# One transpose for both quads' maxima, a filter by two products, group sums by one product, last convolutions with the high parts first, and the last weights' steps ten slots later

## The chip, the core and the metric

The kernel runs on one core of a Trainium2 chip. The metric is device time in microseconds (us), the median of several executions of the whole program. Engines: PE is TensorE, DVE is VectorE, ACT is ScalarE, POOL is GpSimd, SP issues the DMAs.

## What is computed

Four blocks follow each other on x of shape (16, 128, 16, 16) in f32. Cut to what matters here:

```python
def reference(x, ...):
    x = L0(x)   # channel attention per image: softmax(max(E) - E) @ q, E = q q^T; SE gate mixes x and the result
    x = L1(x)   # 1x1 reduce, 3x3 depthwise, BN, relu; fft2; head attention on the spectrum, and
                # fwm = ifft2(fft_feat * fft2(gate * xr)); 1x1 over both; + x
    x = L2(x)   # group norm (32 groups), q k v, 8 heads of 16 channels, softmax over 256 keys, projection, + x
    x = L3(x)   # q, k, v = conv3x3(x); softmax over the 16 images m of q_n . k_m; layer norm; relu; conv3x3; + x
    return x
```

In L1 the gate is one number per channel, so fwm is the inverse transform of gate times the squared spectrum: with the real spectrum kept as two rows of coefficients a and b, it needs a*a, b*b and a*b, each times a matrix of cosines or sines.

## The kernel before

**Tiling.** The 16 images go as 8 pairs (j = 0 to 7, two images m = 0 and 1). Channels or pixels lie on the 128 partitions. A pair's program is a row of 24 slots (`slots`): in slot s each engine does what tables name for it (`PE_SLOTS`, `ACT_SLOTS`, `DVE_SLOTS`, `POOL_SLOTS`). During pair j the slots hold the attention of L2 for pair j, the steps of L1 for pair j+1 (`late`), those of L0 for pair j+2 (`early`), and the convolutions of L3 for pair j-1 (`cj`; the units stand in `CONV_NOW`, `CONV_NEXT`, `CONV_LAST`). Pairs 2 to 5 run in a loop; 0, 1, 6 and 7 are written out. A prologue does the first pair's L0 and L1. Each engine runs its own program strictly in order; semaphores join them. In pairs 0 and 1, where convolutions are missing, PE multiplies ones (`keep_busy`, L1316).

**High and low parts.** A product in f32 accuracy is done as three fast products: high weights times high input, high times low (the rest after rounding), low times high. The convolutions (`product`, L1296 to L1298) do so in units of three, 12 units for each pair and output.

**Maxima.** Each head's scores (L1474) are reduced to a negative row maximum (`row_max`, L1068), one column per head in `nmax2`, one tile of 128 columns for each of the two quads (four heads each). `maxima_t` (L1520) transposes 2 quads x 2 halves, twice a pair. `join_max` (L1061) puts the transposed maxima into spare rows of q, and `ones_rows` (L671) put a one into the matching row of k, so that the transposed scores (`scores_t_pair`, L1509 and L1511) come out with the maximum already taken off, for the exponentials on ACT (L796, `prob`).

**Filter and group sums.** POOL makes `b_signed`, the squares and `a_times_b` (L568 to L571, slot 8); PE multiplies the three by cosines and sines (`filt`, L1393 to L1395, slot 12). The group norm's sums are two products of four columns (`gsum`, L1414 and L1415, slot 17), copied by DVE (L1020).

**Last weights.** The weights of the last convolution are mixed on POOL (`mix_weights`, L542 to L546), halved and rounded on ACT (`split_weights`, L654 to L659), and their low part taken on POOL (`weights_low`, L551 and L554). Slots (7, 5), (7, 7) and (7, 13) hold these steps.

**Last stage.** After the layer norm's factors (`factors`, L1225 to L1229), for each pair i*2+s: ACT applies them (L884), DVE makes four mixtures of neighbouring pixels (`make_windows`, L452 to L457), ACT rounds them (L891), POOL takes the low part (`low_half`, L635; for the first pair DVE does, L1242), PE convolves (12 units into two banks, g = 0 and 1), DVE joins the four partial sums with the input (`last_join`, L1257 to L1266), SP stores. There are two sets of buffers, s = 0 and 1. Ahead of it PE has 34 products of ones (`BUSY_NORM`).

**Constants.** All small matrices come in two DMAs from one array, `SMALL`.

## Time and profile before

| | us |
|---|---|
| median of 3 runs | 474.79 |
| lowest to highest | 474.03 to 476.42 |
| the profiled execution, its own time | 475.27 |
| its span, first to last instruction | 473.5 |
| PE busy | 444.0 |
| DVE busy | 342.1 |
| ACT busy | 254.5 |
| POOL busy | 125.4 |

How to read it: the span is what one core needs from its first to its last instruction. A matmul is pipelined, so that its own duration (281 ns) is longer than the step from one to the next; the chain of waits, which gives each piece of time to what ended last there, shows the step. An f32 product by the exact path is recorded twice (x2).

### The profile page before, as it was taken

The numbers are of one execution on the slowest core, as the hardware profiler recorded it, in microseconds if no ns is written. First come the engines' busy times: TensorE is split into PE (matmuls) and PEld (weight loads), VectorE is DVE, ScalarE is ACT, GpSimd is POOL, SyncE is SP. The second block draws the span as 40 slices with busy tenths as digits, with TensorE's granted clock in tenths as the row PEclk, the third lists the DMA queues.
The fourth block names the chain that finished last, engine by engine and source line by source line (L and its number), as shares of the span: only waits on it lengthen the run. The fifth ranks groups of instructions, "written<-read, shape, count | busy, mean of one in ns | idle before, by whom it ended". The sixth has DMA issues, their size and how long they took to land.

```text
span 473.5 us, 10624 instructions
## 1 busy us (share of the span) xinstructions
PE 444.0 (94%) x3792; PEld 368.3 (78%) x3792; DVE 342.1 (72%) x907; ACT 254.5 (54%) x607; POOL 125.4 (26%) x154
## 2 busy tenths in 40 slices
PE   8898999799999999999999999999968999988995
PEld 7676876667787788778778877778756899888995
DVE  1467666976897798789878878996585353775995
ACT  4525846664756456566556555564554521585550
POOL 6114910351022112211210320121052011524662
PEclk9899999999999999999999999999997999998998
DMA  7120200021010001001100000000000000005111
GB/s 285 47 73 2 72 24 1 2 75 44 1 46 24 1 1 44 22 0 29 33 5 0 22 0 0 1 24 1 1 22 1 2 24 1 1 1 177 46 66 66
DMA packets 10639, 15.28 MB, mean 32 GB/s; under 512 B 624, under 2 KB 8944, under 8 KB 10480
## 3 DMA queue, kind: packets, MB, share of 16 engines
q1 hardware_dynamic: 10608, 14.86, 9.6%
q8 instruction: 20, 0.33, 0.3%
q14 instruction: 11, 0.09, 0.1%
HBM read 10.66 MB, written 4.19 MB: 31 GB/s over the span
## 4 chain that ended last, share of the span: by engine, by line
PE 70%; DVE 16%; ACT 7%; issue 4%; DMA 1%; POOL 1%; DVEq 0%; ACTq 0%; POOLq 0%
PE bank L1296 9%; PE bank L1297 8%; PE bank L1298 8%; PE bank L1533 5%; PE bank L1316 4%; PE bank L1511 4%; PE bank L1474 3%; DVE nmax L1068 2%; PE bank L1509 2%; PE bank L1563 2%; PE bank L1326 2%; PE bank L1520 2%; PE bank L1548 2%; PE bank L1434 2%; DMA x_t<-x_px 1%
## 5 line engine op out<-in xcount | busy, mean ns | idle before, releaser
L1296 PE MATMUL bank<-win,w_hi 128*128 128x256 f32 x360 | 108.5, 301 | 2.3 <-POOL win L635 1.2
L796 ACT ACTIVATE prob<-bank 128x512 f32<-128x512 f32 x128 | 69.6, 597 | 59.0 <-PE bank L1509 58.5
L1297 PE MATMUL bank<-win,w_hi 128*128 128x256 f32 x360 | 101.2, 281 | 0.0
L1298 PE MATMUL bank<-win,w_lo 128*128 128x256 f32 x360 | 101.1, 281 | 0.0
L1068 DVE TENSOR_REDUCE nmax<-bank 128x2 f32<-128x512 f32 x128 | 84.0, 684 | 14.7 <-PE bank L1474 14.6
L1296 PEld LDWEIGHTS bank<-win,w_hi 128*128 128x128 f32 x360 | 67.8, 188 | 6.8 <-POOL win L635 1.8
L1297 PEld LDWEIGHTS bank<-win,w_hi 128*128 128x128 f32 x360 | 68.0, 189 | 0.2
L1298 PEld LDWEIGHTS bank<-win,w_lo 128*128 128x128 f32 x360 | 67.8, 188 | 0.0
L587 POOL TENSOR_TENSOR first<-first 128x256 f32<-128x256 f32 x24 | 17.5, 731 | 141.6 <-ACT first L686 141.6
L1316 PE MATMUL bank<-ones_r 128*128 128x256 f32 x246 | 45.4, 321 | 1.1 <-DVE ones_r L904 1.1
L1511 PE MATMUL bank<-qk 32*128 32x256 f32 x256 | 40.5, 334 | 2.2 <-DVE q_max L1061 2.0
L1316 PEld LDWEIGHTS bank<-ones_r 128*128 128x128 f32 x246 | 36.1, 209 | 4.4 <-DVE ones_r L904 1.1
L1533 PE MATMUL bank<-prob,v_t 128*32 128x256 f32 x512 | 35.1, 393 | 0.0
L1509 PE MATMUL bank<-q_max,qk 32*128 32x256 f32 x256 | 33.6, 279 | 0.0
L1511 PEld LDWEIGHTS bank<-qk 32*128 32x128 f32 x256 | 24.3, 186 | 11.1 <-issue 5.1
L1474 PE MATMUL bank<-qk 32*128 32x256 f32 x256 | 24.7, 332 | 7.8 <-ACT prob L796 3.8
L960 DVE SCALAR_TENSOR_TENSOR even<-red,cst,even 128x256 f32<-128x256 f32 x52 | 27.4, 528 | 1.8
L1474 PEld LDWEIGHTS bank<-qk 32*128 32x128 f32 x256 | 14.9, 186 | 16.6 <-issue 6.0
L1061 DVE SCALAR_TENSOR_TENSOR q_max<-qk,cst,bank 128x256 fp32r<-128x256 f32 x32 | 13.9, 477 | 15.7 <-PE bank L1520 15.7
L1509 PEld LDWEIGHTS bank<-q_max,qk 32*128 32x128 f32 x256 | 24.6, 189 | 0.0
L1533 PEld LDWEIGHTS bank<-prob,v_t 128*32 128x32 f32 x512 | 13.5, 110 | 12.0 <-issue 4.4
L686 ACT ACTIVATE first<-bank 128x512 f32<-128x512 f32 x24 | 14.3, 597 | 14.5 <-PE bank L1298 14.5
(276 smaller groups left out, 970.4 us busy)
## 6 DMA issues: line engine op xcount, KB each, us to landing
x_t<-x_px SPq DMA_DIRECT2D x8, 256.0 KB, 3.2
x_in<-x SPq DMA_DIRECT2D x8, 256.0 KB, 2.8
out<-x_pair SPq DMA_DIRECT2D x8, 256.0 KB, 2.2
q<-out SPq DMA_DIRECT2D x1, 2048.0 KB, 8.3
out<-v SPq DMA_DIRECT2D x8, 256.0 KB, 2.1
w_stage<-convs SPq DMA_DIRECT2D x3, 576.0 KB, 4.2
cst<-small SPq DMA_DIRECT2D x1, 1712.0 KB, 8.8
k<-convs SPq DMA_DIRECT2D x1, 576.0 KB, 4.2
```

The costliest lines, as they stand in the source:

```text
L587: pool.tensor_tensor(first[:, 0, :], first[:, 0, :], first[:, 1, :], ALU.add).then_inc(first_summed, 1)
L796: act.activation(prob[:, x // 4 % 2, x % 4, :, :], bank[ST_BANK[x % 2]][:, :], ACT.Exp, scale=L2_SCALE).then_inc(st_exp, 1)
L960: dve.scalar_tensor_tensor(dwa, tap, wt, dwa, ALU.mult, ALU.add).then_inc(dw_tap, 1)
L1068: dve.tensor_reduce(nmax2[:, m, :, h // 4, col:col + 1], bank[s_bank(n)][:, :].rearrange("p (k s) -> p k s", k=CH), X, ALU.max, negate=Tru ...
L1296: mm(dst, hi, x_hi, start=(row == 0), stop=False)
L1297: mm(dst, hi, x_lo, start=False, stop=False)
L1298: return mm(dst, lo, x_hi, start=False, stop=(row == KH - 1))
L1316: mm(bank[unused][:, 0:HW], ones_r[:, :], ones_r[:, :].unsqueeze(1).to_broadcast([P, 2, P]), start=True, stop=True)
L1474: ins = mm(bank[s_bank(x)][:, k * HW:(k + 1) * HW], q_hl[r, h // 4, m * HW + k * P:m * HW + (k + 1) * P], k_hi[r, h // 4, m * HW:(m + 1) * ...
L1509: ins = mm(dst, k_lo[r, h // 4, key], q_max[r, h // 4, :], start=False, stop=True)
L1511: mm(dst, k_hi[r, h // 4, key], q_hl[r, h // 4, m * HW:(m + 1) * HW], start=True, stop=False)
L1533: ins = mm(bank[O_BANK][a * SLOT:(a + 1) * SLOT, quad * HW:(quad + 1) * HW], v_t[:, m, k, 4 * quad + a, :], prob[:, g % 2, a, k, :], start ...
```

## The change

- `nmax2` keeps one tile for both quads: head h writes column 16 + h // 4 of its 32. One transpose for each half now carries all eight heads, so `maxima_t` has 2 transposes and not 4; both halves of `join_max` read the same bank columns, and `one_row` has two columns, one per quad.
- `filt`: POOL makes a*a + b*b_signed (two squares of 128 columns and an addition) and rewrites two rows of `a_times_b`; PE does two products and not three, and the constant `inv_bb` (256 columns) is gone.
- `gsum`: one product of eight columns; DVE adds the halves in `gvar` (a reduce in place of a copy).
- `last_convs`: all products with the high input of both banks, then those with the low input; in the very last block bank 0 is finished before bank 1. `last_conv` counts each bank, and `last_join` does its first three additions on bank 0 alone. ACT's rounding (`last_split`) comes after the next pair's factors (`last_relu`), and DVE's `factors(1)` ahead of `first_low`.
- The last weights' steps move from slots (7, 5), (7, 7), (7, 13) to (7, 13), (7, 15), (7, 17).

```diff
-MIX_AT, SPLIT_AT, WLOW_AT = {(0, 0): 0, (0, 3): 1, (1, 2): 2, (7, 5): 3}, {(0, 4): 0, (0, 7): 1, (1, 6): 2, (7, 7): 3}, {(0, 6): 0, (0, 9): 1, (1, 9): 2, (7, 13): 3}
+MIX_AT, SPLIT_AT, WLOW_AT = {(0, 0): 0, (0, 3): 1, (1, 2): 2, (7, 13): 3}, {(0, 4): 0, (0, 7): 1, (1, 6): 2, (7, 15): 3}, {(0, 6): 0, (0, 9): 1, (1, 9): 2, (7, 17): 3}
...
-                    pool.tensor_tensor(ab_sq[:, :, :], ab[:, :, :], ab[:, :, :], ALU.mult).then_inc(squares_done, 1)
+                    pool.tensor_tensor(ab_sq[:, 0, :], ab[:, 0, :], ab[:, 0, :], ALU.mult).then_inc(squares_done, 1)
+                    pool.wait_ge(b_signed_done, i + 1)
+                    pool.tensor_tensor(ab_sq[:, 1, :], ab[:, 1, :], b_signed[:, :], ALU.mult).then_inc(squares_done, 1)
                     pool.tensor_tensor(a_times_b[:, :], ab[:, 0, :], ab[:, 1, :], ALU.mult).then_inc(squares_done, 1)
+                    pool.wait_ge(squares_done, 5 * i + 2)
+                    pool.tensor_tensor(ab_sq[:, 0, :], ab_sq[:, 0, :], ab_sq[:, 1, :], ALU.add).then_inc(squares_done, 1)
+                    pool.wait_ge(squares_done, 5 * i + 3)
+                    pool.tensor_tensor(a_times_b[0:2, :], ab[0:2, 1, :], b_signed[0:2, :], ALU.mult).then_inc(squares_done, 1)
...
-                dve.wait_ge(last_conv, 2 * i + s + 1)
+                dve.wait_ge(last_conv, 4 * i + 2 * s + 1)
...
+                dve.wait_ge(last_conv, 4 * i + 2 * s + 2)
                 dve.tensor_tensor(odd, odd, m2, ALU.subtract).then_inc(last_chain, 1)
...
-                    mm(chain_bank(what, i)[:, HW:2 * HW], ab_sq[:, 1, :], c("inv_bb"), start=False, stop=False)
...
-                    mm(bank[1][:, 0:4], c("group"), halves(stats)[:, :, 0, 1:3], start=True, stop=False)
-                    mm(bank[1][:, 0:4], c("group"), halves(stats)[:, :, 1, 1:3], start=False, stop=True).then_inc(gsum_done, 1)
+                    mm(bank[1][:, 0:8].rearrange("p (m e k) -> p m e k", m=2, e=2), c("group"), halves(stats)[:, :, :, 1:3],
+                       start=True, stop=True).then_inc(gsum_done, 1)
...
-                for q in range(QUADS):
-                    for k in range(CH):
-                        o = q * HW + k * P
-                        ins = tr(bank[S_BANK][:, o:o + P], nmax2[:, m, k, q, :], ident)
+                for k in range(CH):
+                    ins = tr(bank[S_BANK][:, k * P:(k + 1) * P], nmax2[:, m, k, :], ident)
...
+            def last_convs(i, s):
+                after(pe, y_done, 4 * i + 2 * s - 2)
+                for g in range(2):
+                    last_high_parts(i, s, g)
+                for g in range(2):
+                    last_low_parts(i, s, g)
```

Three places show what moves. The first is ACT in pair 7: `first_pair` and `w_hi` are the last weights (L654 to L659 before, L660 to L665 after), `win` the windows of pair 6, `prob` the exponentials, `first` a convolution's bank. Before:

```order
L671 ACTIVATE qk<-qk,cst 128x512 x2
L654 ACTIVATE first_pair<-first_pair 128x768
L655 ACTIVATE w_hi<-w_stage 128x768
L659 ACTIVATE w_hi<-first_pair 128x768
L679 ACTIVATE win<-windows 128x4x128
L796 ACTIVATE prob<-bank 128x512 x4
L679 ACTIVATE win<-windows 128x4x128
L796 ACTIVATE prob<-bank 128x512 x2
L759 ACTIVATE o<-bank 128x256
L796 ACTIVATE prob<-bank 128x512 x2
L686 ACTIVATE first<-bank 128x512
```

ACT in the same place after:

```order
L677 ACTIVATE qk<-qk,cst 128x512 x2
L685 ACTIVATE win<-windows 128x4x128
L802 ACTIVATE prob<-bank 128x512 x4
L685 ACTIVATE win<-windows 128x4x128
L802 ACTIVATE prob<-bank 128x512 x2
L765 ACTIVATE o<-bank 128x256
L802 ACTIVATE prob<-bank 128x512 x2
L660 ACTIVATE first_pair<-first_pair 128x768
L661 ACTIVATE w_hi<-w_stage 128x768
L665 ACTIVATE w_hi<-first_pair 128x768
L692 ACTIVATE first<-bank 128x512
```

The three steps on the weights stand behind eight exponentials now, and right ahead of the copy of the convolution's bank.

The second is DVE at the start of the last stage: `la`, `lma`, `lb` are the factors of images 2 to 15, `win` the low part of the first pair's windows, `nmax` (after: `nmax_space`) the second pair's windows. Before:

```order
L456 COPY prob<-x 128x32
L457 TENSOR_TENSOR prob<-x 128x32x7
L1242 TENSOR_TENSOR win<-prob,win 128x2x128 x4
L1225 TENSOR_SCALAR la<-rstd,cst 128x14
L1227 TENSOR_TENSOR lma<-tmv,la 128x14
L1229 TENSOR_SCALAR lb<-lma,cst 128x14
L452 TENSOR_SCALAR nmax<-x 128x32
L453 TENSOR_TENSOR nmax<-x 128x32x7
```

DVE in the same place after:

```order
L456 COPY prob<-x 128x32
L457 TENSOR_TENSOR prob<-x 128x32x7
L1238 TENSOR_SCALAR la<-rstd,cst 128x14
L1240 TENSOR_TENSOR lma<-tmv,la 128x14
L1242 TENSOR_SCALAR lb<-lma,cst 128x14
L1255 TENSOR_TENSOR win<-prob,win 128x2x128 x4
L452 TENSOR_SCALAR nmax_space<-x 128x32
L453 TENSOR_TENSOR nmax_space<-x 128x32x7
```

The factors stand four subtractions earlier.

The third is PE at the end of a block of the last stage's loop and the start of the next, before (`w_hi` and `w_lo` are the weights):

```order
L1296 MATMUL bank<-win,w_hi 128x256
L1297 MATMUL bank<-win,w_hi 128x256
L1298 MATMUL bank<-win,w_lo 128x256
L1769 REGISTER_ALU
L1296 MATMUL bank<-win,w_hi 128x256
L1297 MATMUL bank<-win,w_hi 128x256
L1298 MATMUL bank<-win,w_lo 128x256
```

PE at the end of the last block after, which is the end of its program:

```order
L1785 MATMUL bank<-win,w_hi 128x256 x6
L1783 MATMUL bank<-win,w_hi 128x256
L1784 MATMUL bank<-win,w_lo 128x256
L1783 MATMUL bank<-win,w_hi 128x256
L1784 MATMUL bank<-win,w_lo 128x256
L1783 MATMUL bank<-win,w_hi 128x256
L1784 MATMUL bank<-win,w_lo 128x256
L1783 MATMUL bank<-win,w_hi 128x256
L1784 MATMUL bank<-win,w_lo 128x256
L1783 MATMUL bank<-win,w_hi 128x256
L1784 MATMUL bank<-win,w_lo 128x256
L1783 MATMUL bank<-win,w_hi 128x256
```

Each unit's product with the low input (L1785) has left its unit; six of them close bank 0 before bank 1 begins, and six more close bank 1 behind these rows.

## Rows read from the trace of the kernel before

**Rows 1.** The page: span, and PE's busy time
```profile
span 473.5 us, 10624 instructions
PE 444.0 (94%) x3792; PEld 368.3 (78%) x3792; DVE 342.1 (72%) x907; ACT 254.5 (54%) x607; POOL 125.4 (26%) x154
```

**Rows 2.** Busy in pair 3: PE, PEld, DVE, ACT, POOL; then PE clock, DMA, GB/s
```profile
168.20:211.10 42.90, 42.16 (x384) 33.71 (x386) 35.59 (x96) 25.54 (x64) 7.55 (x11) 1.00 0.06 19
```

**Rows 3.** Chain of waits, pair 3 of the loop (start us, us, what)
```profile
183.51 0.45 PE bank L1520 x4
...
188.16 0.68 DVE nmax L1068
...
193.60 0.38 PE bank L1474 x2
...
201.01 0.22 PE bank L1415 x2
...
205.03 1.00 PE bank L1533 x16
```

**Rows 4.** Chain of waits, pair 0: the filter's third product
```profile
62.20 0.43 PE bank L1395 x2
```

**Rows 5.** Timeline of POOL in pair 3: squares and product
```profile
184.65 0.61 POOL L570 TENSOR_TENSOR att<-xh_ab 128x256 f32<-128x256 f32 x1
185.22 0.45 POOL L571 TENSOR_TENSOR a_times_b<-xh_ab 128x128 f32<-128x128 f32 x1
```

**Rows 6.** Timeline of PE in pairs 1 and 7 (in brackets: idle before, releaser)
```profile
95.92 0.44 PE L1332 MATMUL bank<-cst,att 128*128 128x128 f32 x2 [1.10 <-ACT att L698]
...
355.11 0.58 PE L1474 MATMUL bank<-qk 32*128 32x256 f32 x2 [2.01 <-ACT prob L796]
...
358.72 1.94 PE L1533 MATMUL bank<-prob,v_t 128*32 128x256 f32 x16
...
362.24 0.39 PE L1474 MATMUL bank<-qk 32*128 32x256 f32 x2
```

**Rows 7.** Timeline of ACT in pair 7
```profile
351.26 0.84 ACT L654 ACTIVATE first_pair<-first_pair 128x768 f32<-128x768 f32 x1 [2.57 <-POOL first_pair L546]
...
353.48 0.61 ACT L679 ACTIVATE win<-windows 128x512 fp32r<-128x512 f32 x1
...
364.29 0.60 ACT L686 ACTIVATE first<-bank 128x512 f32<-128x512 f32 x1 [0.18 <-PE bank L1298]
```

**Rows 8.** Busy time by stretch in pair 7 (columns of Rows 2)
```profile
355.00:356.00 1.00, 0.89 (x12) 0.89 (x12) 0.06 (x1) 0.06 (x1) 1.00 (x2) 0.50 0.00 0
```

**Rows 9.** Timeline of PE in the last stage
```profile
426.01 5.80 PE L1316 MATMUL bank<-ones_r 128*128 128x256 f32 x34
431.95 0.39 PE L1296 MATMUL bank<-win,w_hi 128*128 128x256 f32 x1
...
437.65 0.38 PE L1296 MATMUL bank<-win,w_hi 128*128 128x256 f32 x1 [1.17 <-POOL win L635]
...
442.43 0.38 PE L1296 MATMUL bank<-win,w_hi 128*128 128x256 f32 x1 [0.26 <-DVE v L1266]
```

**Rows 10.** Timeline of DVE and POOL in the last stage
```profile
433.03 0.23 DVE L1229 TENSOR_SCALAR lb<-lma,cst 128x14 f32<-128x14 f32 x1
...
434.56 0.39 DVE L453 TENSOR_TENSOR nmax<-x 128x224 f32<-128x224 f32 x1
...
436.18 2.80 POOL L635 TENSOR_TENSOR win<-nmax,win 128x256 fp32r<-128x256 f32 x4 [6.02 <-ACT win L891]
...
438.25 0.99 DVE L453 TENSOR_TENSOR prob<-x 128x224 f32<-128x224 f32 x1
```

**Rows 11.** Timeline of DVE and SP's queue at the end
```profile
468.66 0.42 DVE L1257 TENSOR_TENSOR v<-q,bank 128x256 f32<-128x256 f32 x1 [2.28 <-PE bank L1298]
...
470.93 0.38 SPq L518 DMA_DIRECT2D out<-v  x1
```

**Rows 12.** Timeline of PE in the prologue, waiting for a load
```profile
13.04 1.86 PE L1326 MATMUL bank<-x_t 128*128 128x128 f32 x8 [0.74 <-DMA x_t<-x_px]
```

More of the change, by code:

```diff
@@ L886, in last_inputs, with last_split @@
                                    ACT.Relu, bias=lb[:, bass.ds(n, 1)], scale=la[:, bass.ds(n, 1)]).then_inc(act3_done, 1)
-                after(act, last_conv, 2 * i + s - 1)
+            def last_split(i, s):
+                after(act, last_conv, 4 * i + 2 * s - 2)
                 for h in range(2):
@@ L893, in last_inputs @@
                     ins.then_inc(last_high, 1)
-            last_inputs(0, 0)
-            last_inputs(0, 1)
+            last_relu(0, 0)
+            last_split(0, 0)
+            last_relu(0, 1)
             with act.Fori(1, PAIRS // 2) as i:
-                last_inputs(i, 0)
-                last_inputs(i, 1)
+                last_relu(i, 0)
+                last_split(i - 1, 1)
+                last_relu(i, 1)
+                last_split(i, 0)
+            last_split(PAIRS // 2 - 1, 1)
         @block.vector
@@ L1019, in stage @@
                     dve.wait_ge(gsum_done, i + 1)
-                    dve.tensor_copy(gmv[:, :, :].rearrange("p m k -> p (m k)"), bank[1][:, 0:4]).then_inc(gn_chain, 1)
+                    dve.tensor_reduce(gmv[:, :, :], bank[1][:, 0:8].rearrange("p (m e k) -> p m k e", m=2, e=2), X,
+                                      ALU.add).then_inc(gn_chain, 1)
                     dve.wait_ge(gn_chain, 6 * i + 5)
@@ L1061, in join_max @@
                     dve.scalar_tensor_tensor(q_max[:, q, :], q_hl[:, q, m * HW:(m + 1) * HW].bitcast(F32), c("hi_rows"),
-                                             bank[S_BANK][:, q * HW:(q + 1) * HW], ALU.mult, ALU.add).then_inc(maxt_copied, 1)
+                                             bank[S_BANK][:, 0:HW], ALU.mult, ALU.add).then_inc(maxt_copied, 1)
             def row_max(j, n):
@@ L1269, in _ @@
             last_windows(0, 0)
+            factors(1)
             first_low(0)
             first_low(1)
-            factors(1)
             last_windows(0, 1)
@@ L1763, in _, with last_product, last_high_parts, last_low_parts @@
             keep_busy(BUSY_NORM)
-            def last_convs(i):
-                for s in range(2):
-                    after(pe, y_done, 4 * i + 2 * s - 2)
-                    for g in range(2):
-                        pe.wait_ge(last_low, 4 * i + 2 * s + g + 1)
-                        for k in range(UNITS):
-                            ins = product(3, s, bank[2 * s + g][:, :], g, k)
-                    ins.then_inc(last_conv, 1)
-            last_convs(0)
-            with pe.Fori(1, PAIRS // 2) as i:
-                last_convs(i)
+            def last_product(s, g, k, part):
+                mix, row = 2 * g + k // KH, k % KH
+                o = POS[mix] * KC + row * C
+                x_hi, x_lo = [t[s][:, mix, :, row:row + H, :] for t in (win_hi, win_lo)]
+                dst = bank[2 * s + g][:, k // KH * HW:(k // KH + 1) * HW]
+                if part == "high":
+                    mm(dst, w3_hi[:, o:o + C], x_hi, start=(k == 0), stop=False)
+                    return mm(dst, w3_lo[:, o:o + C], x_hi, start=False, stop=False)
+                return mm(dst, w3_hi[:, o:o + C], x_lo, start=False, stop=(k == UNITS - 1))
+            def last_high_parts(i, s, g):
+                pe.wait_ge(last_high, 4 * i + 2 * s + g + 1)
+                for k in range(UNITS):
+                    last_product(s, g, k, "high")
+            def last_low_parts(i, s, g):
+                pe.wait_ge(last_low, 4 * i + 2 * s + g + 1)
+                for k in range(UNITS):
+                    ins = last_product(s, g, k, "low")
+                ins.then_inc(last_conv, 1)
+            def last_convs(i, s):
[4 more added lines that the diff above has]
+                    last_low_parts(i, s, g)
+            last_convs(0, 0)
+            last_convs(0, 1)
+            with pe.Fori(1, PAIRS // 2 - 1) as i:
+                last_convs(i, 0)
+                last_convs(i, 1)
+            last_convs(PAIRS // 2 - 1, 0)
+            pe.wait_ge(y_done, 2 * PAIRS - 4)
+            for g in range(2):
+                last_high_parts(PAIRS // 2 - 1, 1, g)
+                last_low_parts(PAIRS // 2 - 1, 1, g)
 def constants():
@@ L1804, in constants @@
     t["inv_aa"] = np.array([np.cos(angle(f)) / root for f in half[:2] + pairs])
-    t["inv_bb"] = np.array([np.cos(angle(f)) / root for f in half[2:]] + [-np.cos(angle(f)) / root for f in pairs])
-    t["inv_ab"] = np.array([0 * h for f in half[2:]] + [2 * np.sin(angle(f)) / root for f in pairs])
+    t["inv_ab"] = np.array([(np.cos(angle(g)) - np.cos(angle(f))) / root for f, g in zip(half[:2], half[2:])] +
+                           [2 * np.sin(angle(f)) / root for f in pairs])
     t["sign_b"] = np.where(r < 2, 1.0, -1.0)[:, None]
@@ L1809, in constants @@
     t["hi_rows"] = 1.0 - t["lo_rows"]
-    t["one_row"] = np.where(r % SLOT == DH, 1.0, 0.0)[:, None]
+    t["one_row"] = np.where(r[:, None] % SLOT == DH + np.arange(QUADS)[None, :], 1.0, 0.0)
     col = np.arange(2 * SLOT)
```

22 lines of the change are left out of this document (11 added, 11 removed).

## The prediction, made before the changed kernel was run

> **What bounds the kernel.** I began with the page: PE is busy 444.0 us of a span of 473.5 [rows 1]. A share over the whole program says little, so the busy time by stretch came next. In pair 3, one turn of the loop, PE is busy 42.16 of 42.90 us at a granted clock of 1.00, DVE 35.59, ACT and POOL less [rows 2]. The chain of waits then says whose time it is, place by place: mostly products on PE, but with one stretch of DVE, from its row maximum at 188.16 to the scores that PE starts at 193.60 [rows 3]. A product taken off PE is thus worth its step in the chain where PE is on it, and nothing inside that DVE stretch, where PE only waits a little longer. The timelines of pair 7 and of the last stage show the other kind of loss, PE idle for 2.01, 1.17 and 0.26 us [rows 6, 9].
>
> The profiled execution took 475.27 us, span 473.5 and 1.8 around it. That is 0.48 above the median of 474.79, so I work out what is taken off and subtract it from either.
>
> **Maxima.** Four transposes take 0.45 in the chain [rows 3], 0.11 each. Two fewer save 0.22 at each of 16 places (8 pairs, two images). The addition on DVE behind them reads the same number of columns as before, and waits for the transposes in all places but the first of pair 7, where it has other work ahead. 15 x 0.22 = **3.3 us** (2.2 to 3.5; the low end if every third place has another wait right behind it).
>
> The row has 0.11 us for a transpose with its load of 128 columns. The Trainium skill, page "TensorE: Matmul & The Clock Gate", section "Back-to-back issue gap", states 81 ns as the sustained spacing of such pairs; by it this term would be 15 x 2 x 0.081 = 2.4, an estimate from that page. I keep the row's.
>
> **Group sums.** The second product's 0.22 is on the chain [rows 3]. The one left has eight columns and not four, which a step of this size doesn't show. Eight places (prologue and seven pairs) x 0.22 = **1.8** (1.3 to 1.9). DVE's small reduce for a copy I take at nothing: both are short operations on a few columns, and bound it at 0.1 a pair either way.
>
> **Filter.** The third product is 0.43 in pairs 0 and 1, where it is on the chain [rows 4]. In pairs 2 to 5 it is issued between 188.16 and 193.60, in the stretch that DVE ends: nothing there, but PE's idle time grows by 0.43. Pair 6 may give 0.1. 2 x 0.43 + 0.1 = **0.95** (0.4 to 3.0; the high end if it counts in every pair).
>
> **POOL's part of it.** Before, one operation on 256 columns (0.61) and one on 128 (0.45) [rows 5]. After, three on 128, an addition on 128 and a product on two rows: at a step of some 0.4 each that is five for 2.0, some 1.1 later than before. In the loop POOL's last one then ends near 186.8 and not 185.67, while PE's filter is behind the start of the DVE stretch at 188.16: covered by over a microsecond. In pairs 0 and 1 the low parts of the weights stand right behind on POOL, and DVE's next products wait for them: **-0.3** (0 to -0.8).
>
> **The last weights' steps, pair 7.** Before, ACT stands 2.57 us waiting for POOL's mixture, then does three operations from 351.26 to 353.48, 2.2 us, and only then the windows and the exponentials [rows 7]. PE is idle 2.01 us for the first of these, and its clock falls: 0.50 in the window from 355 [rows 8], where 16 products of values take 1.94 us [rows 6] against 1.00 in pair 3 [rows 3]. At 362.24 the first scores take 0.39 again [rows 6], as at full clock. After, the three operations stand behind eight exponentials. With a full clock throughout I get PE to the point of 362.24 some 2.35 us earlier (0.9 on ACT's exponentials, 0.94 on the values, 0.5 on scores and convolution products at half clock). Something is given back: the three operations now stand right ahead of ACT's copy of the convolution's bank (364.29, idle 0.18 before it [rows 7]); of their 2.2 us most falls where ACT is idle, but I put 0.6 on PE waiting for that copy. And PE will still be idle for over a microsecond twice there, since the chain scores, maxima, exponentials, values is one after another; the clock may fall nonetheless, and then only 0.2 to 0.6 is left. Between 1.75 and 0.4, nearer the first: **1.3** (-0.3 to 2.0).
> The weights' low part on POOL is done four slots later, still far ahead of its first use in the last stage: nothing.
>
> **The start.** The constants shrink by 255 columns of 128 rows, 130 KB. PE waits 0.74 for a load in the prologue [rows 12]; that load is behind the constants. Between 0 and 0.74; I take **0.3**, under the middle, since not all of the queue is constants.
>
> **The last stage.** Before, its first block starts at 431.95, the second at 437.65 after 1.17 idle (POOL's low part), the third at 442.43 after 0.26 (DVE's additions) [rows 9]. A block is 36 products at 0.118 us, 4.3 us with what lies between. After, the first 24 of them need only ACT's rounding, and POOL's low parts have 2.8 us of PE's work as a cover. The start: the 34 products of ones run to 431.8 [rows 9], the inputs' high half is ready before that, so 431.7. Second block: the factors, ready at 433.26 before [rows 10], stand four subtractions earlier, at about 431.75; relu, windows and rounding follow, at 434.85 for their first half, ahead of PE's 436.0. POOL's low parts end near 437.75, where PE needs them at 438.9. Third block from 440.3 and not 442.43: 2.1 gained. The other six blocks take 26.2 us before, 4.37 each; at 4.32, which is PE's own step and also DVE's sum (windows 2.3, additions 2.0), 0.2 more. At the end DVE's six additions take from 468.66 to 470.93, 0.35 to 0.38 each [rows 11]; three are done while PE works on the last bank: 1.1. Sum 2.1 + 0.2 + 1.1 = **3.4** (2.0 to 4.0).
> Against it: POOL's low parts now lie beside DVE's windows. One of these took 0.39 us alone and 0.99 where POOL's operations ran beside it [rows 10]. That is the low end: if DVE's cycle grows by 0.2 in each of seven blocks, 1.4 is gone. The Trainium skill, page "GPSIMD Engine Reference", section "1. Specifications", says that POOL and DVE contend for the memory's interface when a DVE instruction has two inputs there; the two rows point the same way.
>
> **Sum.** 3.3 + 1.8 + 0.95 - 0.3 + 1.3 + 0.3 + 3.4 = 10.75. The profiled execution would take 475.27 - 10.75 = 464.5, the median 474.79 - 10.75 = **464.0 us**, 2.3% less.
>
> **Rivals.**
> 1. The clock. If it falls in pair 7 as before (1.3 becomes 0.3) and the last stage starts later or at half clock (1.5 lost), the time is 464.0 + 2.5 = **466.5**. For it: the idle of 2.01 that went with the fall [rows 6, 8], of which more than one microsecond stays.
> 2. DVE takes over in the loop. Each of its five turns is to shrink by 0.22 x 3 = 0.66. DVE has 35.59 of 42.90 [rows 2], so it isn't full, but if its one stretch at the chain hangs on work that starts by DVE's own earlier steps, the turn stays as it is: 5 x 0.66 = 3.3 lost, **467.3**. Against it: the maxima's and sums' places are on PE with the DVE step behind them [rows 3].
> 3. Slower. In each turn PE's idle time beside the DVE stretch grows by 0.43. If the clock falls there, as at the idle of 2.01, one fall costs up to 3.5 us (7 us from 355 to 362, at half clock), in five turns 17.5: 464.0 + 17.5 = **481.5**. It decides between the idle of 1.10 in pair 1, behind which PE's group of two takes 0.44, and that of 2.01, behind which it takes 0.58 [rows 6]. The idle there would be some 0.5, so this is far.
> 4. More. The filter's 0.43 counts in the loop too, or the clock never falls in pair 7 and nothing is given back: 464.0 - 2.0 - 0.7, about **461.3**.
>
> **Chances.** Forecast 464.0 with its own range of 462 to 466.3: 0.68. Rival 1: 0.13; rival 2: 0.12; rival 3: 0.02; rival 4: 0.05. The range 461.3 to 467.5 takes in rivals 1, 2 and 4 for the most part, and the bounds of the unknown costs. A measurement here can tell about 0.5%, 2.4 us, from no change. Everything but rival 3, and a chance of 0.03 for several small misses together, is faster by more: faster 0.95, same 0.03, slower 0.02.
>
> **What would show it.** Right: two transposes for each image, 0.22 in the chain; one product for the group sums; a loop turn of 42.2 to 42.3 and not 42.90; exponentials in pair 7 from about 353.1 less what was gained before, and no window there with a clock of 0.50; in the last stage no idle of 1.17 before the second block, and only three additions behind PE's last product. Wrong: a turn that shrinks by less than 0.4 (then DVE's stretch has grown); an idle of PE over 1 us before the copy of the convolution's bank in pair 7; DVE's windows at 0.9 each in all blocks of the last stage, with PE waiting for them.

## The result, and the profile after

The changed kernel takes 469.86 us in the median of 13 runs (467.44 to 471.92); the kernel before, run beside it, 476.4 (474.03 to 481.73, 13 runs). The ratio is 0.9861, 95% interval 0.9829 to 0.9894. On the median that the prediction started from, 474.79, that is 468.2 and a gain of 6.6 us, where 10.75 were forecast; both 469.86 and 468.2 lie above the range's upper end of 467.5. By the interval of the ratio the gain is 5.0 to 8.1 us, so 10.75 is clearly missed, the range's edge (7.3) by less than the noise. The direction was right, the sum was not: the prediction is wrong.

The profiled execution took 471.92 us. First its page, the lines that answer to [rows 1]:

```profile
span 470.1 us, 10536 instructions
...
PE 440.0 (94%) x3728; PEld 363.4 (77%) x3728; DVE 343.8 (73%) x907; ACT 254.0 (54%) x607; POOL 133.9 (28%) x178
```

PE has 64 matmuls fewer, POOL 24 instructions more. Now the busy time by stretch (columns as in [rows 2]): one turn of the loop, then three stretches of 2 us in pairs 1, 6 and 7.

```profile
184.36:226.58 42.22, 41.05 (x374) 32.62 (x373) 35.61 (x96) 25.51 (x63) 8.58 (x13) 1.00 0.06 19
98.00:100.00 2.00, 2.00 (x11) 1.55 (x11) 0.66 (x2) 0.55 (x2) 2.00 (x5) 0.50 0.00 0
316.00:318.00 2.00, 2.00 (x21) 1.26 (x24) 1.69 (x4) 1.70 (x5) 0.00 (x0) 0.56 0.00 0
356.00:358.00 2.00, 2.00 (x24) 1.29 (x28) 2.00 (x7) 1.35 (x3) 0.00 (x0) 0.50 0.00 0
```

The turn went from 42.90 [rows 2] to 42.22, as forecast. The granted clock, however, is at its lower level of 1.2 GHz (0.50) not only in pair 7, as before [rows 8], but also in pairs 1 and 6. The chain of waits has the shorter pieces where they were expected, 0.23 for the maxima (0.45 before [rows 3]), and one product for the group sums, without the second one's 0.22:

```profile
184.52 0.23 PE bank L1531 x2
...
201.18 0.39 PE bank L1427 x2
```

The timeline of PE in pair 0 shows what was not forecast, an idle of 0.74 where the kernel before had none. It waits for a row maximum on DVE:

```profile
63.12 0.39 PE L1487 MATMUL bank<-qk 32*128 32x256 f32 x2 [0.74 <-DVE nmax_space L1081]
```

In pair 7 the wait of 2.01 us [rows 6] is 1.24, ACT's exponentials no longer stand behind the weights' steps, but the clock falls all the same (at 355.3 and not 354.7, 1.2 us later as counted from the pair's first maxima), the values take the same 1.94, and there is a new wait of 0.71 for the copy of the convolution's bank. Timeline of PE, then of ACT:

```profile
353.79 0.39 PE L1487 MATMUL bank<-qk 32*128 32x256 f32 x2 [1.24 <-ACT prob L802]
...
355.76 0.58 PE L1487 MATMUL bank<-qk 32*128 32x256 f32 x2 [1.23 <-ACT prob L802]
...
356.92 1.94 PE L1544 MATMUL bank<-prob,v_t 128*32 128x256 f32 x16
...
366.09 0.38 PE L1310 MATMUL bank<-win,w_hi 128*128 128x256 f32 x1 [0.71 <-ACT first L692]
```
```profile
363.24 0.85 ACT L660 ACTIVATE first_pair<-first_pair 128x768 f32<-128x768 f32 x1
363.97 0.84 ACT L661 ACTIVATE w_hi<-w_stage 128x768 fp32r<-128x768 f32 x1
364.71 0.84 ACT L665 ACTIVATE w_hi<-first_pair 128x768 fp32r<-128x768 f32 x1
365.44 0.59 ACT L692 ACTIVATE first<-bank 128x512 f32<-128x512 f32 x1
```

In the last stage the waits of 1.17 and 0.26 [rows 9] have become one of 0.26, and only three additions stand behind PE's end. Timelines of PE and DVE:

```profile
440.31 0.38 PE L1783 MATMUL bank<-win,w_hi 128*128 128x256 f32 x1 [0.26 <-DVE v L1280]
```
```profile
464.79 0.42 DVE L1273 TENSOR_TENSOR v<-v,bank 128x256 f32<-128x256 f32 x1
466.32 0.42 DVE L1276 TENSOR_TENSOR v<-v,bank 128x256 f32<-128x256 f32 x1 [1.11 <-PE bank L1785]
466.65 0.41 DVE L1278 TENSOR_TENSOR v<-v,bank 128x256 f32<-128x256 f32 x1
466.99 0.41 DVE L1280 TENSOR_TENSOR v<-v,bank 128x256 f32<-128x256 f32 x1
```

**How the two executions part.** The starts of the maxima's transposes on PE mark two points in each pair. Against the kernel before, the changed one was ahead by 0.23 us at 52 us, by nothing at 67 (the idle of 0.74), by 0.28 at 96, and behind by 2.12 at 113 (the fall of the clock in pair 1). The loop gave back 0.68 a turn, so that it was ahead by 1.00 at 310, by 0.11 at 324 (the fall in pair 6), by 0.78 at 363, by 0.28 at 366 (the copy), and by 3.33 at DVE's last addition. Before the last stage almost nothing was left of what was counted.

**Reading times here.** One kernel's executions spread by up to 7.7 us, and with it the mean granted clock of an execution, from 0.97 to 0.99 in both kernels: the clock falls at some places in one execution and at others in the next. Over all the executions of the kernels below, a common line fits with 3.2 us for each 0.01 of the mean clock (a least squares fit with one offset for each kernel; 0.7 us is left over). Where a step of a microsecond is to be told, I give beside the median the time that the fit has at a mean clock of 0.985, with about two standard errors: 475.6 (0.2) for the kernel before, 468.4 (0.4) for the changed one. At equal clock the change is thus worth 7.2 us. The mean clock itself is the same in both, 0.981.

### The profile page after: what moved, and what is told of

Read it like the earlier page. It is cut to its first block, busy times and chain, and to the rows that moved or that the text cites. A ratio compares the mean times of both kernels' runs of the same rounds, so it can differ in the third digit from the quotient of the medians.

```text
span 470.1 us, 10536 instructions
## 1 busy us (share of the span) xinstructions
PE 440.0 (94%) x3728; PEld 363.4 (77%) x3728; DVE 343.8 (73%) x907; ACT 254.0 (54%) x607; POOL 133.9 (28%) x178
## 4 chain that ended last, share of the span: by engine, by line
PE 68%; DVE 19%; ACT 7%; issue 4%; DMA 1%; POOL 0%; DVEq 0%; ACTq 0%
PE bank L1310 6%; PE bank L1311 6%; PE bank L1312 6%; PE bank L1544 4%; PE bank L1330 4%; DVE nmax_space L1081 4%; PE bank L1524 4%; PE bank L1487 3%; PE bank L1522 2%; PE bank L1574 2%; PE bank L1783 2%; PE bank L1784 2%; PE bank L1340 2%; PE bank L1785 2%; PE bank L1352 2%
## 5 line engine op out<-in xcount | busy, mean ns | idle before, releaser
L1081 DVE TENSOR_REDUCE nmax_space<-bank 128x2 f32<-128x512 f32 x128 | 83.9, 684 | 14.2 <-PE bank L1487 14.0
L1310 PE MATMUL bank<-win,w_hi 128*128 128x256 f32 x264 | 80.9, 306 | 1.4 <-DVE x_pair L1098 0.7
L1311 PE MATMUL bank<-win,w_hi 128*128 128x256 f32 x264 | 74.3, 281 | 0.0
L1312 PE MATMUL bank<-win,w_lo 128*128 128x256 f32 x264 | 74.2, 281 | 0.0
L1310 PEld LDWEIGHTS bank<-win,w_hi 128*128 128x128 f32 x264 | 49.8, 188 | 5.4 <-issue 1.7
L1311 PEld LDWEIGHTS bank<-win,w_hi 128*128 128x128 f32 x264 | 50.0, 189 | 0.2
L1312 PEld LDWEIGHTS bank<-win,w_lo 128*128 128x128 f32 x264 | 49.7, 188 | 0.0
L1330 PE MATMUL bank<-ones_r 128*128 128x256 f32 x246 | 46.6, 327 | 1.1 <-DVE ones_r L916 1.1
L1524 PE MATMUL bank<-qk 32*128 32x256 f32 x256 | 41.2, 338 | 2.5 <-DVE q_max L1074 2.2
L1487 PE MATMUL bank<-qk 32*128 32x256 f32 x256 | 25.3, 337 | 9.6 <-DVE nmax_space L1081 4.5
L1783 PE MATMUL bank<-win,w_hi 128*128 128x256 f32 x96 | 23.3, 283 | 0.3 <-DVE v L1280 0.3
L1784 PE MATMUL bank<-win,w_lo 128*128 128x256 f32 x96 | 23.2, 282 | 0.0
```

The source lines that it names most:

```text
L1081: dve.tensor_reduce(nmax2[:, m, :, col:col + 1], bank[s_bank(n)][:, :].rearrange("p (k s) -> p k s", k=CH), X, ALU.max, negate=True).then_ ...
L1310: mm(dst, hi, x_hi, start=(row == 0), stop=False)
L1311: mm(dst, hi, x_lo, start=False, stop=False)
L1312: return mm(dst, lo, x_hi, start=False, stop=(row == KH - 1))
L1330: mm(bank[unused][:, 0:HW], ones_r[:, :], ones_r[:, :].unsqueeze(1).to_broadcast([P, 2, P]), start=True, stop=True)
L1487: ins = mm(bank[s_bank(x)][:, k * HW:(k + 1) * HW], q_hl[r, h // 4, m * HW + k * P:m * HW + (k + 1) * P], k_hi[r, h // 4, m * HW:(m + 1) * ...
```

## The experiments

Three causes were open. The first theory: the forecast lost its gain to the clock, which falls at more places. The second: POOL's longer chain, priced at 0.3 us, costs far more. The third: moving the last weights' steps brings nothing. Twelve kernels tell them apart; e1 to e4 ran beside one another, e5 to e8, and e9 to e11 too.

### e1: the last weights' steps back

```diff
-(1, 2): 2, (7, 13): 3}, {... (7, 15): 3}, {... (7, 17): 3}
+(1, 2): 2, (7, 5): 3}, {... (7, 7): 3}, {... (7, 13): 3}
```

> The changed kernel with the last weights' steps back in slots (7, 5), (7, 7) and (7, 13). By the prediction's term this is 1.3 us slower than the changed kernel. By the rival, read from the trace after: the steps ahead of the copy of the convolution's bank cost PE 0.71 there and the clock falls in pair 7 either way, so that moving them brought nothing: within 0.5 us of the changed kernel, or faster. In the trace: ACT waits some 2.5 us for POOL's mixture again, PE idle 2 us before its scores near 355, and no idle of 0.7 behind the copy.

Measured: 470.02 us in the median of 6 (468.68 to 473.91), ratio to the kernel before 0.9862 (0.9814 to 0.9910); 468.6 (0.6) at equal clock, where the changed kernel has 468.4. So the changed kernel with the steps back is 0.2 slower at equal clock, within the errors, and not 1.3: the third theory holds as the kernels stand. The traces say where the two halves go: from the first to the second maxima of pair 7 the changed kernel needs 13.30 us and this one 13.79, from there to DVE's last addition 103.66 and 102.99. 0.49 gained, 0.67 given back at the copy.

### e2: the steps where POOL and ACT are idle

```diff
-(7, 13): 3}, {... (7, 15): 3}, {... (7, 17): 3}
+(7, 0): 3}, {... (7, 1): 3}, {... (7, 3): 3}
```

> The changed kernel with the last weights' steps in slots (7, 0), (7, 1) and (7, 3), where POOL and ACT stand idle for 10 and 3.4 us. If these steps are what costs at both places (2 us at the exponentials before, 0.71 at the copy after), both idles go, and the time is 0.7 to 1.5 us below the changed kernel's; if the chain of scores, maxima and exponentials alone sets pair 7, it is 0 to 0.3 below. The clock may fall there in either case.

Measured: 470.39 us in the median of 6 (469.03 to 474.38), ratio 0.9860 (0.9811 to 0.9909), 469.6 (0.6) at equal clock: about a microsecond slower than the changed kernel, not faster. The stall at the copy is gone (12.84 for the second half of pair 7's distance and 102.97 after it), but pair 7's first half takes 27.93 us from the second maxima of pair 6, where the others take 26.1. The idle time was there on ACT and POOL, and using it cost 1.8 us elsewhere. This was a miss of both forecasts. The rows of DVE and PE in that first half show where the largest part goes: POOL's mixture (L542 to L546) now runs from 327.24 to 330.43, and beside it DVE's operations on the group norm's factors and on `xn` are stretched. This run:

```profile
328.50 0.87 DVE L1045 TENSOR_SCALAR gb<-gma,cst 128x2 f32<-128x2 f32 x1
329.41 1.50 DVE L1048 TENSOR_SCALAR xn<-x,ga,gb 128x256 f32<-128x256 f32 x2
```
```profile
331.95 0.39 PE L1310 MATMUL bank<-win,w_hi 128*128 128x256 f32 x1 [1.24 <-DVE q L1123]
```

The changed kernel, where POOL stands idle at that place:

```profile
329.91 0.23 DVE L1045 TENSOR_SCALAR gb<-gma,cst 128x2 f32<-128x2 f32 x1
330.18 0.73 DVE L1048 TENSOR_SCALAR xn<-x,ga,gb 128x256 f32<-128x256 f32 x2
```

PE waits 1.24 us behind these, where it did not wait at all. Another 0.34 comes at the wait for `x_pair` (1.07 and not 0.73), behind a DVE operation (L452) of 0.49 and not 0.17 beside POOL's low parts. It is the same effect as in pairs 0 and 1 below; no run took it away by itself.

### e3: the filter by three products

```diff
-                    pe.wait_ge(squares_done, 5 * i + 5)
+                    pe.wait_ge(squares_done, 2 * i + 2)
...
                     mm(chain_bank(what, i)[:, HW:2 * HW], ab_sq[:, 0, :], c("inv_aa"), start=True, stop=False)
+                    mm(chain_bank(what, i)[:, HW:2 * HW], ab_sq[:, 1, :], c("inv_bb"), start=False, stop=False)
```

POOL's operations and the filter's constants are those of the kernel before, too.

> The changed kernel with the filter by three products and POOL's squares as before, the rest as changed. By the prediction 0.65 us slower than the changed kernel (0.95 for products in pairs 0, 1 and 6, less 0.3 for POOL). By the rival, read from the trace after (in pair 0 a DVE operation of 0.97 takes 2.09 us beside POOL's later low parts, and PE then waits 0.74): in pair 0 the third product costs nothing net, and the kernel is at most 0.4 slower. In the trace of this one: L1008's operation at about 1.0 us in pair 0, no idle of 0.74 at the scores near 63, a loop turn of 42.23 as with two products.

Measured: 470.35 us in the median of 6 (468.43 to 472.55), ratio 0.9858 (0.9814 to 0.9901), 468.9 (0.6) at equal clock, 0.5 above the changed kernel; the noise of the whole doesn't separate 0 from 0.65. The trace does. A turn, from maxima to maxima, is 42.28 us, and 42.22 in the changed kernel: a product of 0.43 less on PE is worth 0.06 in the loop, where the prediction had nothing. In pair 0 DVE's operation is down to 1.08 from 2.09 (DVE's timeline of this kernel, then of the changed one):

```profile
58.73 1.08 DVE L1002 TENSOR_SCALAR xr<-xh_t,att_inv 128x128 f32<-128x128 f32 x1
```
```profile
59.82 2.09 DVE L1008 TENSOR_SCALAR xr<-xh_t,att_inv 128x128 f32<-128x128 f32 x1
```

The kernel before had the same stretch at that place, and no wait of PE behind it:

```profile
60.17 0.97 DVE L996 TENSOR_SCALAR xr<-xh_t,att_inv 128x128 f32<-128x128 f32 x1
```

From the first to the second maxima of pair 0 it takes 14.21 us here and 14.59 in the changed kernel, though PE has 0.43 more to do. So in pair 0 leaving out the third product gives PE 0.43, and POOL's longer chain takes that back and 0.38 more: some 0.8 in this pair alone, an estimate from these rows.

### e4: products of ones in pair 1

```diff
-... BUSY_PAIR_1 = 13, 2, {s: 3 for s in range(13)}
+... BUSY_PAIR_1 = 13, 2, {**{s: 3 for s in range(13)}, 7: 8}
...
+                        if what == "att0t" and isinstance(j, int) and j == 1:
+                            keep_busy(8, CONV)
```

> The changed kernel with 13 more products of ones in pair 1, in the two places where PE is idle for 0.77 and 1.10 us ahead of where the clock fell to 0.50 at 96 us. If that fall is what the profiled execution lost against the forecast, it is gone in every execution: the slowest of them come down by up to 2.4 us, and no granted clock below 0.98 is seen over the whole span; the fastest ones stay. If the fall has another cause, the spread of 467.4 to 471.9 stays as it is.

Measured: 470.00 us in the median of 6 (467.78 to 472.34), ratio 0.9841 (0.9792 to 0.9890); 469.4 (0.6) at equal clock, 1.0 above the changed kernel. In its profiled execution the clock did not fall at 96 us, but at 64 and at 314, and the spread stayed: a half miss. And although the clock held in pair 1, the stretch between its two maxima took 15.82 us, 1 us more than in the kernel before (14.83, also at full clock) in place of the 0.65 less that two shorter steps should give. Something other than the clock stands there. DVE and POOL at that place, in e10 below, which has the same products of ones:

```profile
99.47 1.96 POOL L554 TENSOR_TENSOR w_lo<-w_stage,w_hi 128x384 fp32r<-128x384 f32 x2
101.40 1.27 POOL L562 TENSOR_TENSOR first_pair<-x_in,first_pair 128x512 f32<-128x512 f32 x1
```
```profile
98.70 0.29 DVE L1003 TENSOR_REDUCE nmax<-xh_t 128x1 f32<-128x128 f32 x1
98.90 1.28 DVE L1081 TENSOR_REDUCE nmax_space<-bank 128x2 f32<-128x512 f32 x2
100.09 2.62 DVE L452 TENSOR_SCALAR windows<-x_pair 128x16 f32<-128x16 f32 x1
102.63 0.27 DVE L453 TENSOR_TENSOR windows<-x_pair 128x112 f32<-128x112 f32 x1
```

A DVE operation on 16 columns takes 2.62 us: it begins at 100.09, while POOL works, and ends at 102.7, when POOL's last operation ends. I call this a hold. In the kernel before the operation takes 0.17, and it starts 0.11 before POOL ends (102.23). POOL, then DVE:

```profile
100.26 1.97 POOL L554 TENSOR_TENSOR w_lo<-w_stage,w_hi 128x384 fp32r<-128x384 f32 x2
```
```profile
102.12 0.17 DVE L452 TENSOR_SCALAR windows<-x_pair 128x16 f32<-128x16 f32 x1
```

Counted from POOL's `b_signed`, the low parts end 1.02 us later in e10 than in the kernel before with the same products of ones (e9), and DVE comes to the operation 0.21 earlier. The reductions ahead of it pass unhindered beside POOL, those that read a bank (1.28 for two) and also the one that reads `xh_t`, in the memory that POOL works in (0.29, as where POOL is idle in e12). With a fall of the clock just before (as in the profiled executions of the changed kernel, e1, e2 and e5), DVE comes to that place later, POOL is done, and L452 takes 0.17 or 0.18; with the clock up (e4, e7, e10) it takes 2.62 or 2.63. The fall and the hold hide one another. In e7 the clock then fell at 108.9, behind PE's wait of 0.74 that the hold had made.

The Trainium skill, page "SBUF — State Buffer", section "SBUF: two separate sides", says that VectorE and GpSimd share a port pair as an exclusive lock, held for a whole instruction, which the loser waits for in full; a VectorE operation asks for it in a 2-port mode or with two inputs in that memory. The full wait is what these rows show; the operation held has one input, and no run shows in which mode it worked. That it lasts for one instruction is not: here it outlasts two ends of POOL's instructions (the two of L554) and goes when the third, L562, has ended.

### e5: five operations on POOL, in the kernel before

```diff
-                    pool.tensor_tensor(ab_sq[:, :, :], ab[:, :, :], ab[:, :, :], ALU.mult).then_inc(squares_done, 1)
+                    pool.tensor_tensor(ab_sq[:, 0, :], ab[:, 0, :], ab[:, 0, :], ALU.mult).then_inc(squares_done, 1)
+                    pool.wait_ge(b_signed_done, i + 1)
+                    pool.tensor_tensor(ab_sq[:, 1, :], ab[:, 1, :], ab[:, 1, :], ALU.mult).then_inc(squares_done, 1)
                     pool.tensor_tensor(a_times_b[:, :], ab[:, 0, :], ab[:, 1, :], ALU.mult).then_inc(squares_done, 1)
+                    ...
```

> The kernel before with one change: POOL's squares as five operations, so that POOL is done 1 us later and everything else on PE is as before (two of the five repeat a product, the output is the same). The prediction's price for this lateness was 0.3 us. The new theory, that a DVE operation which starts while POOL works back to back is held until POOL stops, says: in pair 0 L996's operation takes 2.1 us and not 0.97, in pair 1 a windows operation of 0.17 takes over 2 us unless the clock has fallen just before; PE then waits some 0.7 us in each; 0.8 us lost in pair 0 and up to 2 in pair 1, nothing in the loop, together 1.5 to 2.8 over the kernel before at equal clock.

Measured: 478.11 us in the median of 12, ratio to the kernel before 1.0026 (0.9993 to 1.0058), 476.5 (0.4) against 475.6 (0.2) at equal clock: 0.9 slower. That is above the 0.3 of the prediction and below the 1.5 to 2.8 of the theory. The operation in pair 0 grew as expected (DVE's timeline; [rows 5] shows POOL's shorter form):

```profile
60.45 1.87 DVE L1002 TENSOR_SCALAR xr<-xh_t,att_inv 128x128 f32<-128x128 f32 x1
```

But with its third product of the filter still there, PE is later at the scores and waited for next to nothing: the maxima of pair 0 were 0.14 late, not 0.8. In pair 1 the profiled execution had a fall of the clock at 96 us, behind which DVE was late and not held. What the hold costs depends on how early PE comes to it; the change made PE earlier and POOL later at once. In pair 1 with the clock up, the longer chain was never run without the change's other parts; there the rows under e4 stand for it.

### e6: the low parts moved away from the squares

```diff
-{(0, 6): 0, (0, 9): 1, (1, 9): 2, (7, 17): 3}
+{(0, 6): 0, (0, 15): 1, (1, 8): 2, (7, 17): 3}
```

> The changed kernel with the weights' low parts on POOL moved in pair 0 from slot 9 to 15 and in pair 1 from slot 9 to 8, ahead of the squares, where POOL stands idle for 3.3 us. By the new theory DVE's operation in pair 0 is at about 1.0 us, that in pair 1 at 0.17, and 1 to 2.5 us come back at equal clock. By the prediction's price for POOL, 0.3 at most comes back. In pair 0 the low parts may now hold another short DVE operation (the gate's), which would keep the gain there to 0.

Measured: 467.17 us in the median of 6 (465.39 to 468.62), ratio 0.9801 (0.9754 to 0.9849), against 0.9861 for the changed kernel, whose interval it overlaps; 467.0 (0.6) at equal clock, 1.4 below it. DVE's operation in pair 1 is short again, and in pair 0 the hold moves to a small operation of the gate, as feared; PE still waits 0.34 there (0.74 in the changed kernel):

```profile
60.55 1.41 DVE L995 TENSOR_TENSOR fscale<-gate,n2m 128x1 f32<-128x1 f32 x1
```
```profile
101.30 0.17 DVE L452 TENSOR_SCALAR windows<-x_pair 128x16 f32<-128x16 f32 x1
```

From the first to the second maxima of pair 1 it takes 14.28 us, 0.55 less than the kernel before's 14.83: about what the shorter maxima and the filter are worth (0.65).

### e7: products of ones in pair 7

```diff
+                    if late is None and s in (HEADS + 1, HEADS + 3):
+                        keep_busy(9, FRONT[0])
```

> The changed kernel with 18 products of ones in the two places of pair 7 where PE is idle for 1.24 and 1.23 us. If idle PE is what lets the clock fall there, no fall is seen in pair 7, the 16 products of values near 357 take 1.0 and not 1.94 us, and every execution is 1.5 to 2 us faster. This is what the prediction counted as the larger part of its 1.3 us. If the clock falls for another reason, the time is as the changed kernel's or 0.2 slower.

Measured: 466.64 us in the median of 6 (465.54 to 469.82), ratio 0.9799 (0.9748 to 0.9850): 3 us below the changed kernel's median and by the ratios, whose intervals overlap. In its trace the clock is 1.00 all through pair 7, and the second half of that pair takes 10.93 us and not 13.30, 2.4 less (forecast 1.5 to 2). The fall of the clock in pair 7 comes with PE's idle time: with products of ones there it is gone in every trace (e7 to e12), and without them it is in every one.

### e8: all of it

The edits of e4, e6 and e7, and four products of ones in pair 6, where PE is idle for 0.59 us ahead of the fall at 314:

```diff
+                    if isinstance(j, int) and j == PAIRS - 2 and s == HEADS + 1:
+                        keep_busy(4, FRONT[0])
```

> The changed kernel with all of it: products of ones in pairs 1, 6 (four, where PE is idle for 0.59 us) and 7, and the low parts moved. If clock and POOL are the two causes of what was missing, this is at 464 to 465.5 us, with no fall of the clock between 60 and 420 us and executions within 1 us of each other. If one of them is not, it stays above 466.

Measured: **463.85 us** in the median of 6 (463.60 to 466.10), ratio to the kernel before 0.9750 (0.9704 to 0.9795). It is faster than both kernels, with an interval that doesn't meet that of the changed one. The clock did not fall between 60 and 420 us in its trace, as expected; the executions spread by 2.5 us, where 1 was expected. Pair 7 in two stretches, at full clock:

```profile
344.00:348.00 4.00, 3.01 (x30) 2.34 (x32) 3.07 (x7) 1.72 (x3) 1.99 (x2) 1.00 0.02 4
348.00:352.00 4.00, 4.00 (x53) 3.01 (x54) 3.59 (x11) 2.36 (x5) 0.00 (x0) 1.00 0.00 0
```

The changed kernel in the like stretches:

```profile
350.00:354.00 4.00, 1.78 (x20) 1.20 (x22) 3.06 (x7) 1.72 (x3) 1.90 (x2) 1.00 0.01 4
354.00:358.00 4.00, 2.77 (x36) 1.89 (x36) 3.67 (x11) 2.44 (x5) 0.00 (x0) 0.67 0.00 0
358.00:362.00 4.00, 4.00 (x30) 2.93 (x21) 1.12 (x3) 0.64 (x2) 0.00 (x0) 0.50 0.00 0
```

### e9, e10: both kernels with the same fill

e9 is the kernel before, e10 the changed one, each with e4's products, e8's four, and e7's (15 and 9 in e9, where the first wait is longer).

> The kernel before with products of ones where PE is idle in pair 1 (13), pair 6 (4) and pair 7 (15 and 9). If the clock's falls are the same loss for both kernels, this is 3 to 6 us below the kernel before, and the change, compared between this kernel and the next one with the same fill, is worth what the prediction's sum says without its clock and with the true price of POOL: about 8 us. If the falls hit the changed kernel only, this is within 1 us of the kernel before.

> The changed kernel with products of ones at the same places (13, 4, 9 and 9), the low parts where the change has them. Against the combined kernel it has only POOL's hold on DVE in pairs 0 and 1: 1.5 to 2.8 us slower than it, 465.3 to 466.6, and with a fall near 64 us in some executions, behind PE's wait there. If POOL's price is 0.3 as predicted, it is within 0.5 us of the combined kernel.

Measured: e9 473.25 us in the median of 12 (472.45 to 474.52), ratio 0.9944 (0.9922 to 0.9965); e10 466.37 in the median of 6 (465.34 to 470.07), ratio 0.9821 (0.9780 to 0.9862). By the ratios, fill brings the kernel before 2.7 us (just under the 3 to 6 expected) and the changed one 1.9 (0.9861 to 0.9821): the falls of the clock are a loss in both, and their difference is within the intervals. The first theory does not explain the miss, beyond the part of the 1.3 that was counted on a clock that stays up in pair 7. Between the two filled kernels lie 5.9 us by the ratios and 6.9 in the medians, less than the 8 expected. Between e10 and the combined kernel lie 2.5 us in the medians, 3.4 by the ratios (they ran beside different executions of the kernel before) and 2.0 at equal clock. In the traces it is 2.0: 0.43 in pair 0, where the way from the first to the second maxima takes 14.60 and 14.17, and 1.56 in pair 1 (15.82 and 14.26). That is the price of POOL's hold on DVE, with the rows under e4 as its mechanism. The combined kernel still pays 0.34 for the gate's hold in pair 0. Between e9 and the combined kernel, with fill in both and the hold nearly gone, lie 9.2 us by the ratios: most of the 10.75. PE's side of the hold, timeline of e10:

```profile
106.97 0.38 PE L1487 MATMUL bank<-qk 32*128 32x256 f32 x2 [0.74 <-DVE nmax_space L1081]
```

### e11: the last weights' steps back, at full clock

The combined kernel with e1's edit, and 15 for 9 products of ones at the first place of pair 7.

> The combined kernel (full clock, low parts moved) with the last weights' steps in the slots of the kernel before, and 15 and not 9 products of ones at the first place of pair 7. The prediction's arithmetic at full clock: exponentials 0.9 us earlier for the moved steps, 0.6 given back at the copy, so this is 0.1 to 0.5 slower than the combined kernel. If the moved steps are worth the whole 1.3, it is 1.3 slower; if they only cost (0.65 at the copy), it is up to 0.6 faster.

Measured: 464.55 us in the median of 6 (464.17 to 467.00), ratio 0.9767 (0.9730 to 0.9804); 0.7 above the combined kernel, just over the 0.1 to 0.5 expected. From the first to the second maxima of pair 7 it takes 12.14 us against 10.93: at full clock the moved steps gain 1.2 there. Behind it the combined kernel has PE's wait for the copy again (0.65), so that some half of it stays: PE starts on L1753, ahead of the last stage, at 402.23 and 401.69, with the first maxima of pair 7 at 344.13 and 344.11. That is 0.5 at full clock, as expected; the rest of the difference lies in the last stage, where the clock of this profiled execution fell. The intervals overlap; the order of the two is likely, and not more.

### e12: a control

The edit of e6 in e9's kernel, the kernel before with fill.

> A control: the kernel before with products of ones as in e9 and the weights' low parts moved as in e6. With POOL's two operations for the squares, DVE is held only in pair 0, for 0.97 where 0.44 would do, so that moving the low parts is worth at most 0.5 us: 472.7 to 473.3, as e9. If moving them brings 1.5 us or more here too, they were a loss in the kernel before already, and the five operations of the change are not to blame for it.

Measured: 474.34 us in the median of 12 (472.47 to 475.94), ratio 0.9935 (0.9902 to 0.9969); the fit has e9 and e12 at the same time. That is above the 472.7 to 473.3 expected. In the traces it is 2.05 to 2.11 us behind e9 at each of the maxima from pair 0 to pair 7, all of it there from the start, behind a fall of the clock in the prologue (from 13 to 19 us) that e9 does not have. Moving the low parts is worth nothing in the kernel before. The loss was made by the change.

## Why the prediction was wrong, step by step

- **What bounds the kernel** was read rightly. So was the loop: a turn shrank by 0.68 where 0.66 was forecast, and the filter's third product was worth 0.06 there (e3). The rival of DVE taking over in the loop did not come.
- **Maxima and group sums**, 3.3 and 1.8: right by the loop. In pair 0 the group sums brought nothing, since the scores behind them start 0.49 us after L1427 and started 0.53 after L1414: they wait for something else. 0.2 of the 1.8 was not there. The prologue's filter gave nothing, as forecast.
- **POOL's part of the filter**, -0.3 with a bound of -0.8. This is the step that failed. I had counted POOL as late for those who need its results (the filter's products, covered, and the weights' low parts), and left out who can't work while POOL does. The lateness itself was priced well (1.1 forecast, 1.0 in the loop). The hold was in sight in the trace of before: L453 took 0.99 beside POOL and 0.39 alone [rows 10], which I used as a danger in the last stage and not in pairs 0 and 1, where POOL's chain grows; and in pair 0 L996 took 0.97. The runs show a loss of 2.0 us in place of the 0.3 (e10 against e8), or 2.3 with the 0.34 that e8 still pays, and 1.4 without fill (e6). In the kernel before the hold in pair 0 cost nothing (e12).
- **The last weights' steps**, 1.3 with ends of -0.3 and 2.0. This is the term that missed most after POOL's, though inside its own range. The two halves were sized well (0.9 on the exponentials, 0.6 at the copy: measured 0.5 to 1.2 and 0.7), but the third part, a clock that stays up in pair 7, did not happen: with two waits of 1.24 and 1.23 us PE's clock fell as with 2.01 and 1.22. The value should have been near my low case, 0.2 to 0.6; measured it was 0.2 at equal clock (e1) and -0.2 in the traces (0.49 less 0.67). I had written that the idle of over a microsecond stays, and then took the value nearer the other end.
- **The start**, 0.3: nothing. PE's wait for the load ends at 13.07, and ended at 13.04 [rows 12]; a smaller block of constants ahead of the load doesn't bring it earlier. The row of after:

```profile
13.07 1.26 PE L1340 MATMUL bank<-x_t 128*128 128x128 f32 x8 [0.84 <-DMA x_t<-x_px]
```

- **The last stage**, 3.4 (2.0 to 4.0): 3.0 by the traces (0.30 ahead at the means' last product, 3.33 at the last addition). The gap of 1.17 went as forecast. DVE's two windows operations beside POOL's low parts took 0.97 and 0.96, as feared, and DVE's additions still end 0.26 after PE would go on.
- **The rival of the clock**, 13%, came in part: the clock fell in pair 7, which left even less than the 0.3 it had for the moved steps. The 1.5 that it had for the last stage did not come: the clock fell near 427 us in both kernels. Beyond the 1.3 the clock made no difference between the kernels that the runs can tell (e9, e10).
- **The sum.** 10.75 less 2.0 (POOL, 2.3 in place of 0.3), 1.5 (weights), 0.2 (group sums), 0.3 (start) and 0.4 (last stage) is 6.35; with e6's 1.4 for POOL it is 7.25. Measured 6.6, and 7.2 at equal clock: the terms close the sum within what the runs can tell. The range failed because POOL's bound of 0.8 was taken from what its results are needed for, and because three terms that each had their low end inside the range went low together.

## What to carry to other kernels

Lengthening a chain on GpSimd is not paid by those who wait for its results alone: look which VectorE operations on the same memory now start while it works (not the reductions, here), and find for them, in the trace of before, the row that is long beside GpSimd and short without. A gain that makes the waiting engines earlier makes such a collision more likely. Where TensorE is idle and its clock falls behind that (here 1.24 and 1.23 us close together), price the change at the lower clock unless the idle time itself goes, and fill it with products that nobody reads: that was worth 2 to 3 us here, a third of the change or more.

## What the runs showed of the hardware

- A VectorE operation that starts beside GpSimd can be held through several of GpSimd's instructions: a tensor-scalar operation on 16 columns took 2.62 us and 0.17 without, over the ends of two of them. In the rows looked at, tensor-scalar operations were let go when GpSimd paused (2.62, 2.09, 1.87, 1.08 and 0.97 us), and a tensor-tensor operation at the border of two GpSimd instructions that followed at once (1.41 us, in e6 and e12). Why the two differ was not tested.
- Reductions were not held, whether they read a bank of the accumulator memory (two took 1.28 us beside GpSimd, as elsewhere) or the memory that GpSimd works in (0.29 us, with and without it).
- The granted clock fell in a different subset of the same places (near 14, 64, 97, 314, 354, 427 us, once at 109) in each execution, behind idle times of 0.6 to 2.0 us; in pair 7 it fell in every profiled execution without fill. 3.2 us for each 0.01 of the mean clock is the price in this kernel.
- What stayed open: why the clock falls at a place in one execution and not in the next; how much of the hold in pair 1 the longer chain alone would make, with the clock up.
